# Graph layer, first pass: the copy of the weighted rows shared by ScalarE and VectorE

### What does this kernel compute?

```python
feat_out = h @ W_out + b_out
a_in = jax.ops.segment_sum(feat_in[src] * iw[:, None], dst, num_segments=N)
a_out = jax.ops.segment_sum(feat_out[dst] * ow[:, None], src, num_segments=N)
a = jnp.concatenate((a_in, a_out), axis=1)
```

### Which lines change?

ScalarE copies the first two of the four blocks of an entry and adds the two columns as before. VectorE copies the other two blocks, right after it has built the one-hots of the next entry and before its other work of this entry. It waits for the product and for a free staging slot. A second semaphore counts these copies; GpSimd and TensorE wait for both.

```diff
+ACT_ROWS = 2
...
+        s_evd = sem("later_rows_staged")
...
-                gp.wait_ge(s_ev, group_entries(q))
+                staged = group_entries(q)
+                gp.wait_ge(s_ev, staged)
+                apart(gp)
+                gp.wait_ge(s_evd, staged)
                 apart(gp)
...
-                act.activation(rows[:, :, 1:C], ps[:, :, 1:C], ACT.Copy)
+                act.activation(rows[:, 0:ACT_ROWS, 1:C], ps[:, 0:ACT_ROWS, 1:C], ACT.Copy)
...
                 if i == 1:
                     pe.wait_ge(s_ev, 1)
+                    pe.wait_ge(s_evd, 1)
                 if i >= 2:
 
-                    pe.wait_ge(s_ev, (v & 1) + (i - 1))
+                    read = pe.snap((v & 1) + (i - 1))
+                    pe.wait_ge(s_ev, read)
+                    apart(pe)
+                    pe.wait_ge(s_evd, read)
                     apart(pe)
...
                 if 1 <= i < ENT - 1:
                     pe.wait_ge(s_ev, i)
+                    pe.wait_ge(s_evd, i)
                     restart((1024 - slot).with_bounds(min_val=0, max_val=1024))
...
                 if i + 1 < ENT:
                     spread(i + 1)
+
+                g = group_of(entry(dve, 0, i))
+                slot = ((g & 1) * 1024).with_bounds(min_val=0, max_val=1024)
+                to = ((g & 3) * GST_N).with_bounds(min_val=0, max_val=3 * GST_N)
+                dve.wait_ge(s_scl, g + 1)
+                apart(dve)
+                dve.wait_ge(s_mm, i + 1)
+                rows = GSTF[:, ds(to, GST_N)].rearrange("p (j w) -> p j w", j=QC)
+                ps = low[:, ds(slot, 1024)].rearrange("p (j w) -> p j w", j=QC)
+                v.tensor_copy(rows[:, ACT_ROWS:QC, 1:C], ps[:, ACT_ROWS:QC, 1:C]).then_inc(s_evd, 1)
                 for _ in range(nranks):
                     next(rank, None)
```

### What did one profiled run look like?

One profiled execution on the slowest core, in us unless ns is written; L12 is line 12 of the kernel. 1 busy time (PEld: TensorE's weight loads), 2 busy tenths in 40 slices (PEclk: granted clock), 3 DMA queues, 4 the chain that ended last, 5 costly groups with the idle time before them and its releaser, 6 DMA issues.

```text
span 1483.4 us, 28012 instructions
## 1 busy us (share of the span) xinstructions
PE 1226.0 (83%) x7117; PEld 1007.1 (68%) x7117; DVE 672.4 (45%) x1594; ACT 566.1 (38%) x1490; POOL 864.0 (58%) x880
## 2 busy tenths in 40 slices
PE   2566887998789997477878988999999889999978
PEld 1344665775576665377877988999999666666655
DVE  5974332333353334133443444545555155563564
ACT  6222333333333333233444454556555113313222
POOL 4687777777756766777777777777775011101110
PEclk9986898999889999799999899999999989999989
DMA  6475667777857776556667666777777000010100
GB/s 183 137 214 176 214 226 231 220 235 220 272 184 250 226 226 215 185 188 207 217 197 221 200 220 216 228 242 227 225 246 233 1 18 29 7 36 1 34 18 16
DMA packets 113795, 253.80 MB, mean 171 GB/s; under 512 B 22242, under 2 KB 40168, under 8 KB 113640
## 3 DMA queue, kind: packets, MB, share of 16 engines
q1 hardware_dynamic: 74696, 147.68, 32.9%
q0 software_dynamic: 37632, 103.01, 20.5%
q10 hardware_dynamic: 1312, 1.31, 0.3%
HBM read 193.47 MB, written 58.46 MB: 170 GB/s over the span
## 4 chain that ended last, share of the span: by engine, by line
PE 37%; POOL 23%; issue 17%; DMA 11%; DVE 4%; ACT 3%; POOLq 3%; ACTq 2%; SPq 1%; DVEq 0%
POOL XROW L643 14%; PE bank L934 12%; PE low_banks L1127 9%; POOL rows_by_source L631 8%; PE low_banks L934 7%; DMA XROW<-xn_rows,source_rows 7%; POOLq L617 2%; DMA rows_by_source<-rings,places_by_source 2%; ACT rings L840 2%; PE bank L1029 2%; DMA rings<-edges_by_target 1%; ACTq L384 1%; PE low_banks L1147 1%; PE low_banks L1155 1%; DVE AGG_in L1293 1%
## 5 line engine op out<-in xcount | busy, mean ns | idle before, releaser
L631 POOL DMA_INDIRECT rows_by_source<-rings,places_by_source x392 | 400.7, 1022 | 161.0 <-issue 115.5
L643 POOL DMA_INDIRECT XROW<-xn_rows,source_rows x392 | 399.6, 1019 | 130.8 <-issue 105.3
L1127 PE MATMUL low_banks<-XROW,rings 128*128 x984 | 282.4, 437 | 85.8 <-ACT rings L817 41.3
L1147 PE MATMUL low_banks<-rings 128*128 128x128 f32 x1968 | 258.2, 288 | 80.9 <-ACT rings L840 80.6
L840 ACT ACTIVATE rings<-XROW,small 128x256 f32 x492 | 209.7, 496 | 269.2 <-POOLq L647 226.5
L1147 PEld LDWEIGHTS low_banks<-rings 128*128 128x128 f32 x1968 | 243.2, 202 | 88.6 <-issue 88.2
L1127 PEld LDWEIGHTS low_banks<-XROW,rings 128*128 128x128 f32 x984 | 201.3, 215 | 118.9 <-issue 90.6
L815 ACT ACTIVATE rings<-low_banks x123 | 125.6, 1021 | 353.0 <-PE low_banks L1127 252.4
L1155 PE MATMUL low_banks<-rings 128*128 128x128 f32 x1968 | 246.7, 280 | 0.0
L1155 PEld LDWEIGHTS low_banks<-rings 128*128 128x128 f32 x1968 | 237.5, 197 | 0.0
L1391 DVE SCALAR_TENSOR_TENSOR rings<-rings,target_no 128x512 f32<-128x512 f32 x123 | 91.9, 749 | 169.3 <-PE low_banks L1127 150.0
(11 more groups left out here) (315 smaller groups left out, 1360.6 us busy)
## 6 DMA issues: line engine op xcount, KB each, us to landing
rings<-rows_by_source SPq DMA_DIRECT2D x123, 514.0 KB
rings<-edges_by_target SPq DMA_DIRECT2D x123, 512.0 KB, 5.1
rows_by_source<-rings,places_by_source POOLq DMA_INDIRECT x392
XROW<-xn_rows,source_rows POOLq DMA_INDIRECT x392
xn_rows<-XROW SPq DMA_DIRECT2D x1, 3200.0 KB, 15.3
x_again<-in_x SPq DMA_DIRECT2D x5, 512.0 KB
out<-rings SPq DMA_DIRECT2D x5, 512.0 KB
XROW<-in_x ACTq DMA_DIRECT2D x2, 640.0 KB, 5.8
```

The costliest lines, as they stand in the source:

```text
L631: gp.indirect_dma_start(row_dram[:, :], On(ap=ADDR[:, k:k + 1], axis=0), GST[q % 4][:, j, :], None).then_inc(s_sc[q % 4], 16)
L643: gp.indirect_dma_start(GATH[q % 4][:, j, :], None, xn_dram[:, :], On(ap=SRCI[:, k:k + 1], axis=0)).then_inc(s_ga[q % 4], 16)
L1127: last = mm(low[:, ds((slot + (j * C + 1)).with_bounds(min_val=j * C + 1, max_val=1025 + j * C), C - 1)], OHT[i % 2][:, j * P:(j + 1) * P] ...
L1147: last = mm(bank[i % 2][:, k * P:(k + 1) * P], GW_ROWS[i % 2][:, j, k * P:(k + 1) * P], OHW[i % 2][:, j, :], start=j == 0, stop=j == QC - 1)
```

### How fast was the old version?

| | |
|---|---|
| time, median of 3 | 1477.8 us (1476.82 to 1483.04) |
| the profiled execution | 1485.28 us, span 1483.4 us |
| TensorE matmul busy | 1226.0 us (83%) |
| VectorE busy | 672.4 us (45%) |
| ScalarE busy | 566.1 us (38%) |
| GpSimd busy | 864.0 us (58%) |
| scatters of the first pass, GpSimd | 392, 400.7 us, from 56.7 to 607.6 us |
| copies of the weighted rows, ScalarE | 123, 125.6 us |

### Did it help?

Change in run time: +1.5%.

The kernel with the split copy takes 1502.24 us (median of 4 runs, 1496.04 to 1509.68), the kernel before 1480.21 us in the same comparison (1476.82 to 1483.04): a ratio of 1.0152, 95% interval 1.0098 to 1.0206. It is some 22 us slower.

A forecast was written before the change was run, and what follows sets the result against it. First pass only: GpSimd's scatters set the pace from 100 to 400 us, TensorE mostly from 400 to 607. Terms -5 + 3 + 2 + 2 = +2 us gave about 1480 us, no change, range 1466 to 1492 us.

The forecast's parts named there:

- From 100 to 400 us GpSimd sets the pace and nothing changes: First pass, 100 to 400 us: 231 scatters, one per 1.30 us, set the pace; shorter copy gains nothing unless GpSimd waits for staging.
- ScalarE's copy falls from 1.02 to 0.60 us, and 5 us of that count: First-pass staging: 0.42 us less per entry, 14 us over 33 GpSimd waits; 5 us credited, since most products came late.
- VectorE's copy takes 0.8 us and costs 3 us from 50 to 100 us: From 50 to 100 us: twelve copies, 10 us, do not fit in VectorE's 7.6 us left; 3 us charged.
- Later, VectorE blocked on a free slot evicts and builds the next one-hots later: 2 us: Later first pass: VectorE blocked on a staging slot delays dense evictions and next one-hots; TensorE has little slack; 2 us charged.
- TensorE's extra waits and steps: 2 us: Where TensorE sets the pace: some two 51 ns steps for each of 50 entries, 5 us at most, 2 us credited.
- The way to a faster time, all 33 waits shorter by 0.42 us, 1464 us: Two-entry groups, path to scatter: all 33 waits shrink 0.42 us, VectorE's part hides, 1464 us; over 0.5% faster given 0.25.

### Why was the prediction wrong?

**The main cause.** The kernel is 22 us slower (1502.24 against 1480.21 us) because one copy per entry was put into VectorE's queue, in the middle of the loop product, staging, next product, while that queue also makes the next one-hots and runs the dense work. VectorE takes its instructions in order. It stands for the product and the free slot before it goes on, and everything that waits for the copy stands for what VectorE has ahead of it. TensorE's waits for VectorE ahead of its products went from 29.3 to 78.6 us while those for ScalarE fell from 41.3 to 8.4, and its idle time there grew by 20.5 us in all; GpSimd's waits for staging went from 41.2 to 71.9 us, of which 11.0 is the first scatter's wait, present before as 9.9 us under another name. With VectorE's waits alone and no copy the kernel lost 9.6 us; the copy, 0.69 us each, brought the rest. With the same copy behind VectorE's other jobs the loss was 34 us: both places in the queue that were tried cost time, so it is not one unlucky place alone.

**In order, as the trace shows it.** The Trainium skill, on its page "PSUM — Partial Sum Buffer", section "Engine vs sequencer instructions", calls the queues of ScalarE, VectorE and GpSimd strict FIFO. The trace agrees: at 458.69 us ScalarE's half of an entry was staged, while VectorE's, behind one-hots that stood for a load, was done at 462.20.

**Step by step.** The forecast was about 1480 us, within 1466 to 1492: no change, from a gain of 5 us and costs of 3, 2 and 2 us.

- *From 100 to 400 us GpSimd sets the pace and nothing changes.* For the scatters this held: 230 instead of 231. Yet with the split for entries 14 to 77 alone the kernel lost 8 us, most of it around 400 us, just behind this stretch. A store that VectorE released late explains at most a part of it; the rest is open.
- *ScalarE's copy falls from 1.02 to 0.60 us, and 5 us of that count.* The size was right (0.598 us). With two blocks on ScalarE, none on VectorE and the extra semaphore waits kept, the ratio was 0.9983 (0.9964 to 1.0002), 0 to 5 us: the credit is not refuted, but it holds only if the extra waits cost a few us.
- *VectorE's copy takes 0.8 us and costs 3 us from 50 to 100 us.* It took 0.69 us, and the delay was 4.3 us at the 16th scatter. The reason was off: not that the work did not fit, for VectorE's busy time there fell from 42.42 to 35.46 us, but that it stood waiting.
- *Later, VectorE blocked on a free slot evicts and builds the next one-hots later: 2 us.* This is the step that failed. From the 240th scatter to the last the delay grew by 14 us, from 4.6 to 18.8. The 2 us had no working behind them, and the step named the smaller wait: of VectorE's idle time ahead of its copies the slot ended 48.5 us and the product 163.8 us. That VectorE would stand for the product, and TensorE and GpSimd for its copy, was not counted.
- *TensorE's extra waits and steps: 2 us.* That same kernel, which kept them and had no copy on VectorE, was not slower than the kernel before, so they cost no more than the shorter copy gave; the two together were forecast at -3 us and measured -2.5.
- *The way to a faster time, all 33 waits shorter by 0.42 us, 1464 us.* It did not come, and with nothing at all to do for VectorE the gain was 5 us at most, unless the extra waits cost about 9 us or more; the forecast had them at 5 us at most.

**What stays open.** How the 12 us between the waits alone and the whole change divide: TensorE and GpSimd standing for the copy, or the one-hots pushed back by 0.69 us. Two kernels with added VectorE time and no wait (the one-hots built twice, or 640 unused columns filled ahead of them) lost 17 and 28 us, but their scatters took 15.1 and 32.7 us longer in themselves, which leaves about 2 us or nothing for the added time. Their loss also fell elsewhere: 7.7 and 20.0 us of it between the 64th and the 240th scatter, where the change lost 1 us. This is from single profiles and was not tested with an instruction that leaves the scatters alone. Nor was a kernel tried in which VectorE's half has a queue place that depends on neither load nor one-hots.

### What carries over to other kernels?

Before half of an instruction goes to an idle engine, list what stands ahead of it and behind it in that engine's queue, and what each of these waits for. An engine at 45% may have no place for 0.7 us in the middle of a loop between two others. Price the gain first with a kernel that leaves the moved half out: here it showed that 1.02 to 0.60 us per entry, with the waits that the split needs, was worth 5 us at best.

### What did the runs show of the hardware?

A scatter that GpSimd starts while VectorE builds one-hots, an instruction with two inputs in SBUF, takes longer, by what is left of that instruction less about 0.13 us. In a kernel that builds every entry's one-hots twice and has no copy on VectorE:

```profile
299.71 0.75 DVE L1401 SCALAR_TENSOR_TENSOR x_again<-rings,target_no 128x512 f32<-128x512 f32 x1 [2.23 <-PE low_banks L1136]
...
300.38 0.75 DVE L1403 SCALAR_TENSOR_TENSOR rings<-rings,target_no 128x512 f32<-128x512 f32 x1
300.52 1.44 POOL L636 DMA_INDIRECT rows_by_source<-rings,places_by_source  x1 [0.30 <-issue]
302.26 0.96 POOL L636 DMA_INDIRECT rows_by_source<-rings,places_by_source  x1 [0.30 <-issue]
```

The scatter at 300.52 us starts 0.61 us before the one-hots end and takes 1.44 instead of 0.96 us. From 150 to 400 us of the kernel after the change, 36 scatters start under one-hots and take 0.19 us more on average; the 28 that start under the copy out of PSUM alone take 0.96 us, every one.

A fill, which has no input, costs a scatter nothing by itself, but one-hots right behind a fill can count from the fill on. In the kernel after the change:

```profile
593.14 1.12 DVE L1587 MEMSET AGG_in<- 128x1280 f32 x1 [0.21 <-issue]
593.24 0.96 POOL L636 DMA_INDIRECT rows_by_source<-rings,places_by_source  x1 [0.30 <-ACT rings L822]
594.49 1.12 DVE L1587 MEMSET AGG_in<- 128x1280 f32 x1 [0.22 <-issue]
594.51 2.48 POOL L636 DMA_INDIRECT rows_by_source<-rings,places_by_source  x1 [0.30 <-issue]
595.53 0.63 DVE L1401 SCALAR_TENSOR_TENSOR rings<-rings,target_no 128x512 f32<-128x512 f32 x1
```

The first scatter starts under a fill that another fill follows, and takes 0.96 us. The second starts under a fill with one-hots right behind it, 1.65 us before these end, and takes 1.52 us more. In the ten profiles, 28 scatters start under a fill of 1280 columns with one-hots right behind it: 21 take longer and seven do not, and what decides it is open. The 60 under such a fill with anything else behind it, or a pause, all take 0.96 us. In the kernel that fills 640 unused columns of SBUF ahead of each entry's one-hots, all 47 scatters that start under this fill take longer, 0.70 us on average, each by what is left up to the end of the one-hots less 0.11 to 0.14 us.

The Trainium skill, on its page "SBUF — State Buffer", section "Who interferes with whom", says that a VectorE instruction with two SBUF inputs contends with a GpSimd instruction that reads SBUF, and one with at most one SBUF input, outside certain fast modes, does not. The one-hots (0.19 us more), the copy out of PSUM (none) and the fill by itself (none, 60 times) agree.
